# A graph layer on one core: row fetches by SyncE, column copies from block 3 on, other chunk sizes, and a reordered end

**Profiler page.** The page is one execution under the profiler, slowest core; times in us unless marked ns, Lnnn a source line. Parts: engine busy times, 40 slices in busy tenths (PEclk is TensorE's granted clock), DMA queues, the critical chain, the costliest instruction groups (busy, mean ns, idle before and its releaser), DMA issues.

```text
span 1871.3 us, 53888 instructions
## 1 busy us (share of the span) xinstructions
PE 1586.8 (85%) x9686; PEld 1491.0 (80%) x9686; DVE 1620.7 (87%) x13212; ACT 1674.7 (89%) x14707; POOL 1393.2 (74%) x1478
## 2 busy tenths in 40 slices
PE   5988988988888988889888888898888888888886
PEld 5887877878787878878787878787887878787875
DVE  4489999988988898898888988988898889988986
ACT  0269999999999999999999999999999999999993
POOL 7777777777777777777777777777777777777773
PEclk8987577576767576675667576767666676767676
DMA  9744344344344344443444343443443443443442
GB/s 289 258 156 133 111 130 133 111 131 132 111 130 134 109 132 120 121 133 116 125 133 121 120 133 111 130 133 111 130 130 112 130 133 109 132 123 119 132 125 55
DMA packets 124543, 244.83 MB, mean 131 GB/s; under 512 B 44504, under 2 KB 83730, under 8 KB 110786
## 3 DMA queue, kind: packets, MB, share of 16 engines
q1 hardware_dynamic: 75337, 141.69, 22.8%
q0 software_dynamic: 46944, 96.24, 18.9%
q10 hardware_dynamic: 1921, 3.43, 0.6%
HBM read 228.12 MB, written 13.12 MB: 129 GB/s over the span
## 4 chain that ended last, share of the span: by engine, by line
ACT 78%; PE 7%; DVE 5%; issue 4%; ACTq 4%; DMA 1%; DVEq 0%; SPq 0%
ACT acc L464 64%; ACT msg L493 10%; ACTq L331 4%; ACT acc L473 2%; DVE acc L1063 2%; PE banks L665 2%; PE banks L690 2%; ACT stdev L454 2%; PE banks L641 1%; DMA acc<-xT 1%; PE banks L667 1%; DVE msg L1103 1%; DVEq L331 0%; PE banks L694 0%; PE banks L652 0%
## 5 line engine op out<-in xcount | busy, mean ns | idle before, releaser
L566 POOL DMA_INDIRECT rows<-y_rows,src_idx x1371 | 1299.5, 948 | 417.8 <-issue 417.8
L464 ACT ACTIVATE acc<-acc 128x4 uint8 x13968 | 1407.8, 190 | 48.2 <-issue 38.7
L1063 DVE COPY acc<-acc 128x4 uint8 x10864 | 878.0, 198 | 42.5 <-issue 36.7
L690 PE MATMUL banks<-acc,msg 128*128 128x48 f32 x3328 | 628.6, 350 | 246.9 <-ACT msg L493 219.2
L690 PEld LDWEIGHTS banks<-acc,msg 128*128 128x128 f32 x3328 | 609.4, 274 | 285.5 <-issue 284.3
L665 PE MATMUL banks<-wm,edge_buf 128*128 128x128 f32 x3328 | 704.9, 368 | 1.0 <-DVE acc L1133 1.0
L665 PEld LDWEIGHTS banks<-wm,edge_buf 128*128 128x128 f32 x3328 | 599.1, 264 | 17.6 <-issue 1.2
L493 ACT ACTIVATE msg<-msg 128x512 f32<-128x512 f32 x416 | 255.8, 615 | 57.7 <-DVE msg L897 33.4
L1103 DVE TENSOR_TENSOR msg<-banks,rows 128x512 f32<-128x512 f32 x404 | 274.6, 680 | 8.7 <-PE banks L665 6.2
L694 PE MATMUL banks<-acc,ones 128*32 128x48 bf16 x1664 | 130.0, 204 | 0.0
L667 PE MATMUL banks<-wm,acc 128*128 128x128 f32 x388 | 106.2, 370 | 0.0
(11 more groups left out here) (91 smaller groups left out, 755.9 us busy)
## 6 DMA issues: line engine op xcount, KB each, us to landing
edge_buf<-edgesT SPq DMA_DIRECT2D x104, 1024.0 KB
rows<-y_rows,src_idx POOLq DMA_INDIRECT x1371
acc<-xT SPq DMA_DIRECT2D x25, 256.0 KB, 5.5
y_rows<-acc SPq DMA_DIRECT2D x25, 256.0 KB, 5.3
xT_buf<-xT SPq DMA_DIRECT2D x102, 60.0 KB
x_buf<-x_rows SPq DMA_DIRECT2D x102, 60.0 KB
out<-out_buf SPq DMA_DIRECT2D x102, 60.0 KB
acc<-columns_of_blocks SPq DMA_DIRECT2D x97, 1.0 KB
```

Source lines behind the costliest of these rows:

```text
L464: ins = act.activation(x_bytes[:, 4 * to:4 * to + 4], x_bytes[:, bass.ds(value - COLUMN_BASE, 4)], ACT.Copy)
L566: pool.indirect_dma_start(into[:, j * F:(j + 1) * F], None, table, bass.IndirectOffsetOnAxis(ap=indices[:, tile:tile + 1].bitcast(U32), ax ...
L690: pe.matmul(seg_places[:, bass.ds(place, WINDOW)], msg[:, s, j * F:(j + 1) * F], onehot[:, half, GROUP * s + j, :], start=False, stop=(j = ...
L1063: ins = dve.tensor_copy(x_bytes[:, 4 * to:4 * to + 4], x_bytes[:, bass.ds(value - COLUMN_BASE, 4)])
```

**Starting point.**

- Time, median of 3 runs: 1874.76 us (1871.6 to 1884.77)
- The profiled execution: 1873.18 us, span 1871.3 us
- Busy: ScalarE (ACT), VectorE (DVE): 1674.7 us (89%), 1620.7 us (87%)
- Busy: TensorE (PE), GpSimd (POOL): 1586.8 us (85%), 1393.2 us (74%)
- Busy in 1000 to 1400 us: ACT, DVE, PE, POOL: 383.4, 358.9, 345.8, 302.8 us
- Mean granted TensorE clock: 0.687 of full speed
- Chain of waits: ACT, PE, DVE: 78%, 7%, 5% of the span
- Clearing of one segment bank by DVE (L940): 0.338 us, one per block
- Idle of POOL between gathers, 600 to 1700 us: 267.9 us in 879 gaps

**Reference program.**

```
n = 12500 nodes, 128 features; 212500 edges, sorted by dst
msg   = relu(concat(x[src], edge_attr) @ W_msg + b_msg)         # one row per edge
mean  = segment_sum(msg, dst) / max(counts, 1)                  # one row per node
h     = concat(x, mean) @ W_upd + b_upd
h     = relu(layernorm(h) * gamma + beta + x)
out   = layernorm(x + h)                                        # all float32
```

**Modification.**

1. In every fifth block from block 11 on (19 blocks), tile 13 of 16 is fetched by SyncE: 128 DMAs of one row each, with the row number from a register, spread over the block steps (18 and 8 per step), into two buffers of their own.
2. Column tiles exist from block 3 on instead of block 6. Lists for blocks 3 to 5 are made early, and their columns copied during blocks 1, 2 and 3.
3. The chunks of copies have other sizes; VectorE copies 116 columns per block and ScalarE 140 (112 and 144 before).
4. A used segment bank is cleared by a TensorE product with zeros instead of a VectorE memset.
5. The x operand of the node update is taken from the resident x instead of a DMA per tile.
6. The last block, the last node tiles and the last roll are reordered, and unused tiles of the last group are skipped.

```
-DVE_CHUNKS = (((16, 12),) * 4,) * 2
-ACT_CHUNKS = (((20, 16),) * 4,) * 2
+DVE_CHUNKS = (((12, 20), (12, 16), (12, 16), (12, 16)),) * 2
+ACT_CHUNKS = (((12, 24), (12, 24), (12, 24), (12, 20)),) * 2
+FIRST_COLUMNS = 3
+ROW_FIRST = 11
+ROW_EVERY = 5
+ROWS_EDGES, ROWS_STORE = 18, 8
+ROWS_LOADED = 16
...
         def tiles_gathered(b, s):
             tiles = tiles_with_edges(GROUPS * b + s)
-            return min(tiles, GROUP - COLUMN_TILES[b % 2]) if b >= LISTED and s == GROUPS - 1 else tiles
+            if s == GROUPS - 1 and has_columns(b):
+                tiles = min(tiles, GROUP - COLUMN_TILES[b % 2] - (b in row_blocks))
+            return tiles
...
         def has_columns(b):
-            return LISTED <= b <= LAST_COLUMNS
+            return FIRST_COLUMNS <= b <= LAST_COLUMNS
...
+        def copied_during(b):
+            return {1: FIRST_COLUMNS, 2: FIRST_COLUMNS + 1, 3: None}.get(b, b + 1 if has_columns(b + 1) else None)
...
+            def fetch_rows():
+                for k, b in enumerate(row_blocks):
+                    sp.wait_ge(row_list_in[k % 2], 16 * (k // 2 + 1))
+                    if k + 1 < len(row_blocks):
+                        list_rows(k + 1)
+                    if k >= 2:
+                        sp.wait_ge(added[GROUPS * (b % 2) + GROUPS - 1], row_blocks[k - 2] // 2 + 1)
+                    for r in range(0, P, ROWS_LOADED):
+                        values = register_values(mybir.EngineType.SP, row_list[0:1, k % 2, r:r + ROWS_LOADED], 0, n_nodes - 1)
+                        for e, value in enumerate(values):
+                            into = rows_mixed[r + e:r + e + 1, k % 2, (GROUP - MOST_TILES - 1) * F:(GROUP - MOST_TILES) * F]
+                            sp.dma_start(into, y_dram[bass.ds(value, 1), :]).then_inc(tile_rows_in[k], 16)
+                            yield
...
             def fetch(b):
                 sp.wait_ge(z_ready, GROUPS * (b - 2) + GROUPS)
                 sp.dma_start(edge_buf[:, b % 2, :], edgesT[b, :, :]).then_inc(edges_in[b % 2], 16)
+                if b >= FIRST_ROWS:
+                    some_rows(ROWS_EDGES)
...
+                if b >= FIRST_ROWS:
+                    some_rows(ROWS_STORE)
                 if b >= 3:
                     load_node(b - 3)
...
+            def clear_segment(t):
+                pe.wait_ge(seg_copied, t + 1)
+                pe.matmul(banks[:, seg_bank(t), 0:2 * SEG], nothing[:, 0:P], nothing[:, 0:2 * SEG], start=True, stop=True,
+                          skip_group_check=True)
...
                     if s == 1 and b >= LAG + 1:
+                        clear_segment(b - LAG - 1)
                         update_tile(b - LAG - 1)
+                    if s == 2 and b == NB - 1:
+                        update_tile(b - LAG)
...
                     if s == 3 and b >= LAG:
                         roll(b - LAG)
-                        if b <= NB - SEGMENTS + LAG:
-                            zero_segments(seg_bank(b - LAG) - 4, seg_bank(b - LAG) - 3)
...
-            for k in range(SUM_LAG):
-                sum_group(NS - SUM_LAG + k, GROUPS - SUM_LAG + k, 1, last_places[k])
-            update_tile(UPDATES - 2)
-            update(UPDATES - 1, ...)
+            sum_group(NS - 2, GROUPS - 2, 1, last_places[0])
+            pe.wait_ge(second_step, SECOND * (UPDATES - 1))
+            for t in range(REST):
+                last = pe.matmul(banks[0:NT, PRODUCTS, t * F:(t + 1) * F], x_all[:, (NB - LAG + t) * NT:(NB - LAG + t + 1) * NT],
+                                 wu[:, 0, :], start=True, stop=True, skip_group_check=True)
+            last.then_inc(own_ready, 1)
+            sum_group(NS - 1, GROUPS - 1, 1, last_places[1])
```

More of the change, by code:

```diff
@@ L25 @@
+import itertools
 from contextlib import ExitStack
@@ L91, in graph_layer @@
     STAGED = YRING * WIDE
-    assert F == P and 0 < REST and REST * F <= 512 and COLS >= 4 * STAGED
+    assert F == P and 0 < REST and REST * F <= BANK - WINDOW and REST <= ZRING and COLS >= 4 * STAGED
     assert NB >= LISTED + 4 and (NB - FIRST) * TILES >= (GROUPS - 1) * GROUP * F
@@ L234, in graph_layer @@
         column_f_made = sem("column_f_made")
+        early_f_made = sem("early_f_made")
+        early_lists_turned = sem("early_lists_turned")
+        early_lists_made = sem("early_lists_made")
+        early_lists_out = sem("early_lists_out")
         columns_turned = sem("columns_turned")
@@ L241, in graph_layer @@
         bias_rows = sem("bias_rows")
+        row_blocks = tuple(range(ROW_FIRST, NB - 2, ROW_EVERY))
+        row_list_in = [sem(f"row_list_in{k}") for k in range(2)]
+        tile_rows_in = [sem(f"tile_rows_in{k}") for k in range(len(row_blocks))]
         rolled = sem("rolled")
@@ L283, in graph_layer @@
         block = ctx.enter_context(nc.Block())
-        CONSTS = 7
+        CONSTS = 8
         PREP = 25
@@ L304, in tiles_with_edges, with tiles_used, rows_of @@
             return max(0, min(GROUP, -(-n_edges // P) - GROUP * group))
+        def tiles_used(group):
+            return max(1, tiles_with_edges(group))
         def tiles_gathered(b, s):
             tiles = tiles_with_edges(GROUPS * b + s)
-            return min(tiles, GROUP - COLUMN_TILES[b % 2]) if b >= LISTED and s == GROUPS - 1 else tiles
+            if s == GROUPS - 1 and has_columns(b):
+                tiles = min(tiles, GROUP - COLUMN_TILES[b % 2] - (b in row_blocks))
+            return tiles
+        def rows_of(b, s):
+            if s == GROUPS - 1 and b in row_blocks:
+                return rows_mixed[:, row_blocks.index(b) % 2, :]
+            return rows[:, GROUPS * (b % 2) + s, :]
         def has_columns(b):
-            return LISTED <= b <= LAST_COLUMNS
+            return FIRST_COLUMNS <= b <= LAST_COLUMNS
         def column_blocks(b):
-            return (b - LISTED) // 2 + 1
-        def products_of(bank):
-            return [(banks[0:NT, bank, 0:F], banks[0:NT, bank, F:2 * F], banks[0:NT, bank, 2 * F:2 * F + 1])]
+            return (b - FIRST_COLUMNS) // 2 + 1
+        def copied_during(b):
+            return {1: FIRST_COLUMNS, 2: FIRST_COLUMNS + 1, 3: None}.get(b, b + 1 if has_columns(b + 1) else None)
         def chunks_of(chunks, s):
@@ L373, in column_list, with list_rows, some_rows @@
                 sp.dma_start(column_at[0:1, slot, :], columns_dram[bass.ds(b, 1), :]).then_inc(columns_in[slot], 16)
+            def list_rows(k):
+                sp.dma_start(row_list[0:1, k % 2, :], row_list_dram[row_blocks[k]:row_blocks[k] + 1, :])\
+                  .then_inc(row_list_in[k % 2], 16)
+            def fetch_rows():
[11 more added lines that the diff above has]
+                            yield
+            row_fetches = fetch_rows()
+            def some_rows(count):
+                for _ in itertools.islice(row_fetches, count):
+                    pass
             def fetch(b):
@@ L378, in fetch @@
                 sp.dma_start(edge_buf[:, b % 2, :], edgesT[b, :, :]).then_inc(edges_in[b % 2], 16)
[L379 to L383, removed]
+                if b >= FIRST_ROWS:
+                    some_rows(ROWS_EDGES)
+                if b >= FIRST_COLUMNS + 1 and has_columns(b + 1):
+                    sp.wait_ge(dve_columns[(b - 1) % 2], DVE_PARTS[(b - 1) % 2] * column_blocks(b - 1))
+                    sp.wait_ge(act_columns[(b - 1) % 2], ACT_PARTS[(b - 1) % 2] * column_blocks(b - 1))
                     column_list(b + 1, (b + 1) % 2)
@@ L476, in relu @@
             def relu(b):
-                slot = (b + 1) % 2
+                copied = copied_during(b)
+                ahead = copied is not None
+                slot = copied % 2 if ahead else 0
                 at = ACT_FIRST[slot]
-                ahead = has_columns(b + 1)
                 if ahead:
+                    act.wait_ge(columns_in[slot], 16 * column_blocks(copied))
                     values = load_columns(slot, at, ACT_CHUNKS[slot][0][0])
@@ L488, in relu @@
                         if k == 0:
-                            if s == GROUPS - 1 and has_columns(b + 2):
-                                act.wait_ge(columns_in[b % 2], 16 * column_blocks(b + 2))
                             act.wait_ge(added[GROUPS * (b % 2) + s], b // 2 + 1)
-                            act.activation(msg[:, s, :], msg[:, s, :], ACT.Relu).then_inc(relu_done, 1)
+                            used = tiles_used(GROUPS * b + s) * F
+                            act.activation(msg[:, s, 0:used], msg[:, s, 0:used], ACT.Relu).then_inc(relu_done, 1)
                         if ahead and k < len(following):
                             values = load_columns(slot, at, following[k])
+                    if b == NB - 1:
+                        if s == 0:
+                            copy_segment(b - LAG)
+                            square_root(b - LAG - 2, 1)
+                            square_root(b - LAG - 1, 0)
+                        if s == 1:
+                            square_root(b - LAG - 1, 1)
```

(141 more changed lines are left out.)

100 lines of the change are left out of this document (51 added, 49 removed).

**Estimate beforehand.** The prediction took four engines as nearly full, ScalarE's copies binding and GpSimd's gathers setting the end in the last blocks; 26 us from GpSimd plus 7 us at the end, 33 us off 1874.8, gave about 1841 us, range 1822 to 1860.

**Outcome.** The kernel now needs 106.4% more time.

The changed kernel took 3877.94 us (3875.07 to 3881.31, four runs) beside 1879.74 us of the kernel before (median of four runs): the ratio is 2.0639, 95% interval 2.0546 to 2.0733. The forecast was 1841 us, range 1822 to 1860.

What follows compares the result with a forecast made beforehand.

Steps and rivals of the forecast that it cites:

- The step that failed: ScalarE's column copies: four of 144 per block go to VectorE, so a block takes about 17.25 us instead of 17.65.
- The other side: SyncE issuing up to 26 row fetches per block at 0.85 us: 22 us, ending near 2270 us; chance of slower 0.07.
- The block: ScalarE's time per block of column copies: about 17.25 us, or a little less, over 100 blocks.
- stay level: VectorE per block: four more copies add 0.32 us, the clearing it loses took 0.34 us, so its load hardly changes.
- 29 hoped for: ScalarE's column copies over 100 blocks: ending at 1800 us, 29 us earlier than 1829.6.
- The start: ScalarE's column copies can start at block 1's rectifier, at 75.3 us instead of 117.7, for 100 blocks instead of 97.
- GpSimd: Gathers: 19 go to SyncE, 6 fall away, 31 us; less 5 us for slower blocks 1 and 2, leaving 26 us.
- The end: Last copy to last store, 41 us before: own products ahead, one addition fewer, penultimate update inside last block save about 7 us.

**Why the prediction was wrong.**

**The main cause: six 4-byte elements laid ahead of the lists of column numbers.** All lists that are loaded to registers are carved one behind the other out of one scratch area. The six moved the lists from which ScalarE, VectorE and TensorE load their registers to 8 bytes past a 16-byte boundary. Such a load took 0.21 to 0.25 us per register in place of 0.06 to 0.08 (24 registers on ScalarE: 5.2 us, aligned 1.6 to 1.7 us), and a block took 37.4 us in place of 17.7. With two unused elements added, which put these lists back on a boundary, the time fell from 3877.9 to 1976.2 us. With two unused elements put ahead of the column list in the old kernel, and no part of the change, it rose from 1875.5 to 3856.7 us.

The Trainium skill, "Runtime: NRT & Kernel Launch", section "Instruction fetch mechanics", has TENSOR_LOAD at about 200 ns per register, even in bulk; it speaks of the loads that the runtime places around a kernel, from HBM. The loads here read SBUF. The misaligned ones come near that figure (0.21 to 0.25 us). The aligned ones don't: they took 0.06 to 0.08 us per register, the measurement decides, and for the old kernel's loads of four registers and more the figure would have been about three times too high.

Why it doubles the whole kernel: the two engines load 256 registers per block between them, ScalarE 140. At 0.215 us each that is 30 us of a 37.4 us block. A copy needs its column number in a register, and while the queue loads it issues none: a load of 24 registers ran from 2008.3 to 2013.5 us, and the first of its copies began at 2013.49 us. Part of each load runs while ScalarE still works on earlier copies, so that it stood idle for 1885 us in 100 such blocks, 19 us each.

**The step that failed: a ScalarE block of about 17.25 us, where 37.4 us were measured.** The forecast was the old 17.65 us less four copies, with the register loads taken to be as long as before, or a little better hidden. It had no term for their place in memory. The old kernel's column and place loads of four registers and more are all aligned, so its rows could not price it, but the layout lines of the full change had the six elements.

**The other side was put on the wrong engine.** The rival was SyncE with up to 26 row fetches per block at up to 0.85 us, ending near 2270 us. A fetch took about 0.4 us (12 in 4.79 us on its queue), half of that. With every fetch taken out of the changed kernel it still took 3873.1 us. With all lists aligned and the fetches in place it took 1889.6 us; without the fetches, and with the column list and TensorE's places aligned, 1884.8 us. SyncE did hold up the kernel once: when two unused elements, put in to align the other lists, had moved its own list off its boundary, its 16-register loads went from 1.23 to 3.53 us, and the time was 1976.2 us.

**Without the accident the forecast would still have missed.** With every list aligned the kernel took 1889.6 us, 0.9% more than the old one (interval 0.4 to 1.3%), not 1841 us, and above the range of 1822 to 1860 us. Four of its terms missed:

- *The block.* It measured 17.48 us between 600 and 1700 us (63 one-hot matrices between 602.4 and 1685.9 us: 1083.5/62), not 17.25. It was 17.67 in the old kernel. ScalarE's relief was real, but VectorE then set the pace. The forecast had VectorE "stay level", which was read as harmless; level at about 17.5 us is itself a bound. The chain of waits went from 78% ScalarE to 74% VectorE plus 7% its register loads. Over 100 blocks 0.23 us are 23 us of the 29 hoped for.
- *The start.* The forecast let the copies begin at 75.3 us and run on from there. They began at 84.3 us, 9 us later; 7 of the 9 had been lost ahead of them (the PSUM copies that ScalarE makes just before began at 71.95 us, in the old kernel at 64.58). They were not made in every block from then on either. The description of the change has columns copied during blocks 1, 2 and 3; in the code those of blocks 3 and 4 are copied during blocks 1 and 2, those of block 5 during block 4, and none during block 3. In the stretch from 116 to 128 us ScalarE made no copy at all. 1800 + 23 + 9 is 1832 us, and with these 12 us 1844 us; the last copy ended at 1844.9 us (1842.92 plus 2.01 in the timeline), where the forecast had 1800.
- *GpSimd.* It was to gain 26 us from 25 gathers fewer. They did fall away, but its last gather began at 1843.8 us, as in the old kernel, so it gained nothing at the end. It was held back at the start (10.2 us up to 74.0 us, where the old kernel had 3.2 us, and 6.9 us up to 115.8 us) and from 100 us on it waited for VectorE 52 times, 39.9 us in all with the 6.9 us, where the old kernel shows no such wait. Without the fetches on SyncE it waited once, 7.3 us, and its last gather began at 1852.5 us: 9 us later and not the 24 us of 19 gathers.
- *The end.* From the last copy (1844.9 us) to the end of the span it took 42.3 us, the old kernel 39.7 us (1831.6, by the timeline, to 1871.3), where the forecast had 41 us and 7 us less. (It had read the old kernel's last copy at 1829.6 us, off the chain of waits, which shows only the copies on the chain.) The part behind TensorE's last sum did shrink, 16.0 us (from 1871.2 us) for 20.2 us (from 1851.1 us). But from the last copy to that sum it took 26.3 us for 19.5. A further update and the last tiles' own products had been moved in there; what each of them costs was not measured.

What is not settled: what the TensorE clearing and the other chunk sizes are worth each, and what 19 tiles on SyncE cost or give (one trace each shows a block of 17.48 us with them and 17.39 us without).

**What to carry to other kernels.**

Put each list that is loaded to registers on a 16-byte boundary, and each chunk of four or more registers too, and assert it: a scratch allocator that hands out single elements makes the place of one list depend on the size of another. When idle time is put down to "issue" on engines that load registers, look at the line of the loads before anything else. And when work is moved off a bounding engine, price the engine that gets it by its own block time, as "level" may mean that it is the next bound, a few tenths of a microsecond away.

**What the runs showed of the hardware.**

- A load of registers from SBUF that starts 4 or 8 bytes past a 16-byte boundary took about 0.2 us per register on ScalarE, VectorE, SyncE and TensorE (SyncE: 16 registers in 3.53 us; TensorE: 4 in 1.00 us). On the boundary, and in multiples of four registers, it took 0.06 to 0.08 us (1.23 and 0.33 us).
- Loads of only two registers, which TensorE does once at the start and once at the end, took 0.73 and 0.54 us in the changed kernel, where the first starts on a boundary and the last 8 bytes past one, and 0.73 and 0.56 us in the old kernel, where it is the other way round. So the boundary made no difference to them, and they took longer than four aligned registers in 0.33 us. No run tried other counts.
- The two offsets cost the same: 3856.7 us for 8 bytes and 3868.9 us for 4, one run each.
- SyncE issued DMAs of one row, with the row number in a register, at about 0.4 us each. With every list aligned no engine is shown waiting for one of them, and SyncE has 0% of the chain of waits.
